# First loads of a mixture-of-experts kernel cut into halves, and the second chunk's weights queued without a wait

## What was changed

The first chunk's weights come by two DMAs, gate first and up second; the first halves of x's first and second block (columns 0 to 255 of 512) come by DMAs of their own, the one on ScalarE's queue and the other on SyncE's, and their other halves on ScalarE's queue. x's third block moves to SyncE's queue. SyncE no longer waits for x before it issues the second chunk's weights. The splits of the first weights and of the first x block follow these pieces, and TensorE's first passes are put in a new order: those of the first x block first, in the order in which their pieces are due. One warm-up matmul of nine is taken out.

```diff
@@ -32,7 +32,10 @@
 JOBS = 1 + TOP_K
 CHUNKS = JOBS * CPE
 ALL = BATCHES * CHUNKS
-WARM_UP = 9
+WARM_UP = 8
+
+
+FIRST = 256
 
 
 PLAIN = 2
@@ -168,6 +171,9 @@
         acc = [[bank(f"acc{k}_{t}") for t in range(HALVES)] for k in range(KT)]
 
         cond_in = sem("cond_in")
+        gate0_in = sem("gate0_in")
+        x00_in = sem("x00_in")
+        x10_in = sem("x10_in")
         x0_in = [[sem(f"x0_in{k}_{t}") for t in range(HALVES)] for k in range(KT)]
         x1_in = [sem(f"x1_in{t}") for t in range(HALVES)]
         gu_in = [sem(f"gu_in{i}") for i in range(WS)]
@@ -175,6 +181,9 @@
         g_in = [sem(f"g_in{i}") for i in range(GS)]
         small_in = sem("small_in")
         zeros_done = sem("zeros_done")
+        gate0h_done = sem("gate0h_done")
+        gate0l_done = sem("gate0l_done")
+        x00h_done = sem("x00h_done")
 
         top_done = sem("top_done")
         pick_found = sem("pick_found")
@@ -278,11 +287,13 @@
                     sp.wait_ge(mix_done, BATCHES * (q - GS + 1))
                 sp.dma_start(g[:, q % GS, :], mix[:, q, :]).then_inc(g_in[q % GS], 16)
 
-            load_gate_up(0, SHARED)
-            load_x0(1, 0)
+            sp.dma_start(gu_raw[:, 0, G0:G1 + 1, :].rearrange("p k n -> p (k n)"), w_gate_up[SHARED, 0][:, 2 * P:]
+                         ).then_inc(gate0_in, 16)
+            sp.dma_start(gu_raw[:, 0, U0:U1 + 1, :].rearrange("p k n -> p (k n)"), w_gate_up[SHARED, 0][:, 0:2 * P]
+                         ).then_inc(gu_in[0], 16)
+            sp.dma_start(xblock(0, 1, 0)[:, :FIRST], xT[0, 0, :, 1, :FIRST]).then_inc(x10_in, 16)
+            load_x0(0, 1)
             load_x0(1, 1)
-            for k in range(KT):
-                sp.wait_ge(x0_in[k][1], 16)
             load_gate_up(1, SHARED)
             load_down(0, SHARED)
             load_gate_up(2, SHARED)
@@ -471,14 +482,19 @@
                 act.activation(y[:, n, :], place[:], ACT.Identity, bias=bias_out[:, 0, n % KT:n % KT + 1]
                                ).then_inc(final_out, 1)
 
-            act.dma_start(xblock(0, 0, 0), xT[0, 0, :, 0, :]).then_inc(x0_in[0][0], 16)
-            act.dma_start(xblock(0, 0, 1), xT[0, 1, :, 0, :]).then_inc(x0_in[0][1], 16)
+            act.dma_start(xblock(0, 0, 0)[:, :FIRST], xT[0, 0, :, 0, :FIRST]).then_inc(x00_in, 16)
+            act.dma_start(xblock(0, 0, 0)[:, FIRST:], xT[0, 0, :, 0, FIRST:]).then_inc(x0_in[0][0], 16)
+            act.dma_start(xblock(0, 1, 0)[:, FIRST:], xT[0, 0, :, 1, FIRST:]).then_inc(x0_in[1][0], 16)
             act.dma_start(logits[:].rearrange("p b e -> p (b e)"),
                           cond.rearrange("b e -> (b e)").unsqueeze(0).to_broadcast([P, BATCHES * EXPERTS])
                           ).then_inc(cond_in, 16)
             act.wait_ge(zeros_done, 1)
             act.activation(table_scratch[:], zeros[:, 0:1], ACT.Exp)
-            split_x0(R1, 0, 0)
+            act.wait_ge(x00_in, 16)
+            act.copy(xb_high[0][:, R1, :FIRST], xblock(0, 0, 0)[:, :FIRST]).then_inc(x00h_done, 1)
+            act.wait_ge(x0_in[0][0], 16)
+            act.copy(xb_high[0][:, R1, FIRST:], xblock(0, 0, 0)[:, FIRST:]).then_inc(xbh_done, 1)
+            act.wait_ge(x10_in, 16)
             split_x0(R2, 1, 0)
             split_x0(X01, 0, 1)
             split_x0(R3, 1, 1)
@@ -753,9 +769,15 @@
                 dve.tensor_scalar(pick_safe[:], pick[:], float(EXPERTS - 1), None, ALU.min).then_inc(pick_done, 1)
 
             dve.memset(zeros[:], 0.0).then_inc(zeros_done, 1)
-            dve.wait_ge(gu_in[0], 16)
-            dve.tensor_copy(gu_high[:, 0, 0:4, :], gu_raw[:, 0, 0:4, :]).then_inc(guh_done, 1)
-            gate_up_low(0)
+            for first, landed, high_done, low_done in ((G0, gate0_in, gate0h_done, gate0l_done),
+                                                       (U0, gu_in[0], guh_done, gul_done)):
+                two = slice(first, first + 2)
+                dve.wait_ge(landed, 16)
+                dve.tensor_copy(gu_high[:, 0, two, :], gu_raw[:, 0, two, :]).then_inc(high_done, 1)
+                dve.wait_ge(high_done, 1)
+                dve.tensor_tensor(gu_low[:, 0, two, :], gu_raw[:, 0, two, :], gu_high[:, 0, two, :].bitcast(F32),
+                                  ALU.subtract).then_inc(low_done, 1)
+            dve.wait_ge(x00h_done, 1)
             split_x(0, R1, xblock(0, 0, 0))
             split_x(0, R2, xblock(0, 1, 0))
             dve.wait_ge(cond_in, 16)
@@ -865,24 +887,34 @@
                 pe.wait_ge(gul_done, c + 1)
 
             def first_half():
+                def one_pass(out, weights, block, v, place, columns=slice(0, TN), start=False, stop=False):
+                    return pe.matmul(out[:, columns], weights[:, 0, block, :], v[:, place, columns], start=start, stop=stop,
+                                     skip_group_check=True)
+
+                gate, up = bank_x, bank_y[0]
+                high, low = xb_high[0], xb_low[0]
+                pe.wait_ge(gate0h_done, 1)
+                pe.wait_ge(x00h_done, 1)
+                one_pass(gate, gu_high, G0, high, R1, slice(0, FIRST), start=True)
+                pe.wait_ge(xbh_done, 1)
+                one_pass(gate, gu_high, G0, high, R1, slice(FIRST, TN))
+                pe.wait_ge(gate0l_done, 1)
+                one_pass(gate, gu_low, G0, high, R1)
                 pe.wait_ge(guh_done, 1)
-                for n, place in enumerate((R1, R2)):
-                    pe.wait_ge(xbh_done, n + 1)
-                    for out, block in ((bank_x, (G0, G1)[n]), (bank_y[0], (U0, U1)[n])):
-                        pe.matmul(out[:], gu_high[:, 0, block, :], xb_high[0][:, place, :], start=n == 0, stop=False,
-                                  skip_group_check=True)
+                one_pass(up, gu_high, U0, high, R1, start=True)
                 pe.wait_ge(gul_done, 1)
-                for n, place in enumerate((R1, R2)):
-                    for out, block in ((bank_x, (G0, G1)[n]), (bank_y[0], (U0, U1)[n])):
-                        pe.matmul(out[:], gu_low[:, 0, block, :], xb_high[0][:, place, :], start=False, stop=False,
-                                  skip_group_check=True)
-                for n, place in enumerate((R1, R2)):
-                    pe.wait_ge(xbl_done, n + 1)
-                    for out, block in ((bank_x, (G0, G1)[n]), (bank_y[0], (U0, U1)[n])):
-                        ins = pe.matmul(out[:], gu_high[:, 0, block, :], xb_low[0][:, place, :], start=False, stop=n == 1,
-                                        skip_group_check=True)
-                        if n == 1:
-                            ins.then_inc(gate_done[0] if out is bank_x else up0_done, 1)
+                one_pass(up, gu_low, U0, high, R1)
+                pe.wait_ge(xbh_done, 2)
+                one_pass(gate, gu_high, G1, high, R2)
+                one_pass(gate, gu_low, G1, high, R2)
+                one_pass(up, gu_high, U1, high, R2)
+                one_pass(up, gu_low, U1, high, R2)
+                pe.wait_ge(xbl_done, 1)
+                one_pass(gate, gu_high, G0, low, R1)
+                one_pass(up, gu_high, U0, low, R1)
+                pe.wait_ge(xbl_done, 2)
+                one_pass(gate, gu_high, G1, low, R2, stop=True).then_inc(gate_done[0], 1)
+                one_pass(up, gu_high, U1, low, R2, stop=True).then_inc(up0_done, 1)
 
             def plain_half(c, t, gate, up, place0, place1, ready, up_done):
                 if c:
```

## The program it belongs to

```python
def _gemma_mlp(x, gate_w, up_w, down_w):
    g = jnp.einsum('bsh,hi->bsi', x, gate_w)
    u = jnp.einsum('bsh,hi->bsi', x, up_w)
    return jnp.einsum('bsi,ih->bsh', jax.nn.gelu(g, approximate=True) * u, down_w)
# x: 2 batches x 1024 tokens x 256 features, float32; 8 experts with 1024 inner columns, and a shared one
# each batch adds its two best experts (weighted) and the shared one:
x = x + sum_of_experts(x, cond_8, skill_gate, skill_up, skill_down) + _gemma_mlp(x, *shared)
x = x + lora_layer(x, cond_8)              # dense + 8 weighted rank-16 updates
x = x + masked_mixture(x, cond_8, ...)     # twice: 256 x 256 weights mixed from 8, times a mask
```

## The kernel as it stood

| what | value |
|---|---|
| median of 3 runs | 391.35 us (391.1 to 391.73) |
| profiled execution: own time, span | 391.07 us, 389.0 us |
| TensorE matmul, busy | 383.9 us (99%) |
| VectorE, busy | 318.8 us (82%) |
| ScalarE, busy | 259.0 us (67%) |
| GpSimd, busy | 83.2 us (21%) |
| granted TensorE clock, 0 to 8 us and after | 1.00 (the 2.4 GHz level) |
| first load of gate and up weights, issued, first use | 0.75 us, 4.46 us |
| x blocks on the ScalarE queue, 256 KB each, issue to landing (median) | 4.3 us |
| x blocks on the SyncE queue, 256 KB each, issue to landing (median) | 4.7 us |
| second chunk's gate and up weights, issued | 6.59 us |

### One profiled run, no edit

How to read it: one execution, slowest core, us unless ns; L and a number is a source line. 1 busy time by engine, 2 the same in 40 slices (tenths; PEclk the granted TensorE clock), 3 DMA queues, 4 the chain that set the end, 5 groups by cost and what they waited for, 6 DMA issues and landing times.

```text
span 389.0 us, 5879 instructions
## 1 busy us (share of the span) xinstructions
PE 383.9 (99%) x1721; PEld 317.3 (82%) x1721; DVE 318.8 (82%) x506; ACT 259.0 (67%) x471; POOL 83.2 (21%) x149
## 2 busy tenths in 40 slices
PE   7999999999999999999999999999999999999997
PEld 4888888888888888888888888888888888888886
DVE  4988898899899888888978888998897877877653
ACT  6777567767767766665677667567676666766454
POOL 0447112212311311221221122113111222110000
PEclk9999999999999999999999999999999999999999
DMA  5931212312312232231221113222111121100014
GB/s 193 336 107 55 70 40 77 98 44 68 101 50 67 74 104 67 82 96 42 71 79 42 40 45 101 74 67 74 49 40 43 46 63 48 52 14 27 2 54 162
DMA packets 19855, 28.83 MB, mean 74 GB/s; under 512 B 2672, under 2 KB 9456, under 8 KB 19824
## 3 DMA queue, kind: packets, MB, share of 16 engines
q1 hardware_dynamic: 19248, 27.73, 23.1%
q10 hardware_dynamic: 576, 0.73, 0.6%
HBM read 26.36 MB, written 2.10 MB: 73 GB/s over the span
## 4 chain that ended last, share of the span: by engine, by line
PE 98%; DMA 1%; ACT 0%; SPq 0%; DVE 0%; issue 0%
PE gate L856 12%; PE gate L855 12%; PE gate L854 12%; PE acc L855 11%; PE acc L856 11%; PE acc L854 11%; PE up_even L855 5%; PE up_even L856 5%; PE up_even L854 5%; PE up_odd L856 5%; PE up_odd L855 5%; PE up_odd L854 5%; DMA x<-xT 1%; PE up_even L949 0%; ACT xb_high L370 0%; PE gate L872 0%
## 5 line engine op out<-in xcount | busy, mean ns | idle before, releaser
L401 ACT ACTIVATE gelu<-gate 128x512 f32<-128x512 f32 x96 | 58.1, 606 | 54.3 <-PE gate L856 54.3
L345 POOL TENSOR_TENSOR gu_raw<-gu_raw 128x256 f32<-128x256 f32 x46 | 34.2, 744 | 254.0 <-DVE h_low L619 228.8
L854 PE MATMUL acc<-h_high,dn_high 128*128 128x512 f32 x192 | 74.9, 390 | 0.0
L855 PE MATMUL acc<-h_high,dn_low 128*128 128x512 f32 x192 | 74.8, 390 | 0.0
L856 PE MATMUL acc<-h_low,dn_high 128*128 128x512 f32 x192 | 74.7, 389 | 0.0
L854 PE MATMUL gate<-xb_high,gu_high 128*128 128x512 f32 x190 | 73.9, 389 | 0.0
L856 PE MATMUL gate<-xb_low,gu_high 128*128 128x512 f32 x190 | 73.9, 389 | 0.0
L855 PE MATMUL gate<-xb_high,gu_low 128*128 128x512 f32 x190 | 73.9, 389 | 0.0
L625 DVE TENSOR_TENSOR gate<-gate,t 128x512 f32<-128x512 f32 x46 | 32.2, 700 | 32.4 <-ACT p L433 32.4
L590 DVE TENSOR_TENSOR gu_low<-gu_raw,gu_high 128x896 fp32r<-128x896 f32 (+1 forms) x48 | 52.1, 1088 | 0.2
L386 ACT CAST gu_high<-gu_raw 128x896 fp32r<-128x896 f32 x46 | 44.2, 962 | 0.0
(11 more groups left out here) (161 smaller groups left out, 675.9 us busy)
## 6 DMA issues: line engine op xcount, KB each, us to landing
gu_raw<-w_gate_up SPq DMA_DIRECT2D x48, 256.0 KB, 2.7
dn_raw<-w_down SPq DMA_DIRECT2D x48, 128.0 KB, 2.0
g<-mix SPq DMA_DIRECT2D x16, 256.0 KB, 3.0
x<-xT SPq DMA_DIRECT2D x2, 512.0 KB, 6.4
outT<-y SPq DMA_DIRECT2D x4, 256.0 KB, 2.0
x<-xT ACTq DMA_DIRECT2D x2, 256.0 KB, 4.3
x<-xT SPq DMA_DIRECT2D x2, 256.0 KB, 4.7
m<-masks SPq DMA_DIRECT2D x1, 512.0 KB
```

The source lines that it names most:

```text
L345: step(pool.tensor_tensor(gu_raw[:, s, E1:E3 + 1, :], gu_raw[:, s, U1:G0 + 1, :], gu_raw[:, s, U0:U0 + 1, :].to_broadcast([P, 2, P]), ALU. ...
L401: act.activation(gelu[:, t, :], (bank_x, bank_z)[t][:], ACT.Gelu_apprx_tanh).then_inc(gelu_done[t], 1)
L854: pe.matmul(out, w_high, v_high, start=start, stop=False, skip_group_check=True)
L855: pe.matmul(out, w_low, v_high, start=False, stop=False, skip_group_check=True)
```

## Forecast, written ahead of the run

The prediction took TensorE's unbroken row of passes to set the end: 0.9 us gained, about 0.5 lost to a new wait and 0.2 to overlap, 0.2 us net, giving 391.15 us, range 390.3 to 391.9.

## On the chip

Run time went up by 0.57%.

The changed kernel takes 393.43 us (median of 8 runs, 392.96 to 394.64) against 391.37 us for the kernel before in the same comparison: ratio 1.0057, 95% interval 1.0045 to 1.007. It is slower by about 2 us. The profiled execution took 392.96 us, with a span of 391.1 us (before: 391.07 and 389.0 us). Four of the eight executions had a mean granted clock of 0.999 to 1.00 and took 392.96 to 393.29 us, the other four 0.991 to 0.996 and 393.57 to 394.64 us; the profiled one is of the first kind.

What follows compares the result with a forecast made beforehand.

Steps and rivals of the forecast that it cites:

- TensorE's unbroken row of passes: TensorE, after two early waits for x's high halves, the second ending at 6.47 us, runs without a wait to the end.
- the first half ends 0.9 us sooner: On TensorE, ten passes after 6.47 us become about eight after 6.0, at about 0.23 us each: some 0.9 us sooner.
- the second chunk is held by a chain: Passes at 11.59 us need the weights' low half, subtracted by 11.25 us behind hidden product, gelu, table load and x's copies.
- the new wait of TensorE is about 0.5 us: TensorE, sooner through the first half, waits anew for the second chunk's operands, losing about 0.5 us of the gain.
- x's last block comes no later: ScalarE's last copy needs x's last block, behind just as many bytes as before; gain there put at 0 to 0.4 us.
- GpSimd's sums, released earlier, take back up to 0.27 us: The sums may overlap VectorE's subtraction, taking 0.95 instead of 0.68 us beside them; counted as 0.2 us lost.
- The slower case that was named: x's last block lands 0.5 us later in smaller packets while sums stretch VectorE's early chain: about 392.3 us; slower 0.09.

## Afterwards

### Why the prediction was wrong

The main cause of the loss: SyncE no longer waits for x before it issues the second chunk's weights and the loads after them, and with these large transfers under way x's last block and the router's logits (8 KB) land late; both are on the critical chain, while the second chunk's weights were not. In the changed kernel ScalarE's last copy of x ended at 9.87 us instead of 7.46, VectorE's first work on the logits started at 8.79 us instead of 7.06, and the second chunk's passes started at 13.60 instead of 11.59 us: 2.01 us of the 2.1 us by which the span grew. With that wait alone put back, everything else of the change kept, the kernel took 391.71 us against 391.23 us for the kernel before in that comparison, ratio 1.0003 (0.9989 to 1.0017). With that wait alone taken out of the kernel before, it took 392.54 us, ratio 1.0024 (1.0009 to 1.0039).

Point by point:

- **That TensorE's unbroken row of passes sets the end** held. Nothing after 13.60 us made TensorE wait, and the shift there is the shift of the end.
- **That the first half ends 0.9 us sooner** was too much: its last pass started at 8.11 instead of 8.64 us, 0.53 us sooner. The second x block was expected at 5.3 us; its copy started at 5.72 us, against 5.80 before. What was won came from the two passes fewer that are left after this block.
- **That the second chunk is held by a chain through x's last copy, the exponentials, the table load, gelu, the hidden product and the subtraction** held, in both directions. With the wait back, the first half was 0.29 us sooner and the second chunk 0.08 us, and the time did not change; in the changed kernel the chain was 2.2 to 2.4 us late at each of its links (7.46 to 9.87 us, 8.04 to 10.28, 9.96 to 12.21, 10.57 to 12.81). What it left out is the logits, which the exponentials need as much as x's last copy. In the changed kernel the work on them ended at 9.23 us, 0.64 us ahead of that copy.
- **That the new wait of TensorE is about 0.5 us** was too little for the same reason: the two new waits took 1.47 + 0.55 = 2.02 us. The first ended with the low part of x's third block, which stands on VectorE behind the logits, the second with the low part of the second chunk's weights.
- **That x's last block comes no later, because just as many bytes stand ahead of it**, is the step that failed. It was put at a gain of 0 to 0.4 us; it was a loss of 2.4 us (the end of ScalarE's last copy). Being ahead in the queue did not protect it. Up to the time at which x was complete, 2022 KB had moved, some 0.7 MB more than x and the first weights, so bytes of later transfers moved ahead of its end; and between 5 and 7 us all transfers together made only 102 GB/s, though the engines were busy 62% of that time. With only two transfers of 512 KB behind x (one execution), the last copy started at 9.85 us and the rate was 114 GB/s; with one of 256 KB it started at 7.63 us. So low a rate is not needed for the delay, though: with the wait alone taken out of the kernel before, it was 187 GB/s in that stretch, and the last copy still started only at 8.21 us. The Trainium skill's page "DMA: Bandwidth & Descriptors", section "Queues, rings and completion order", says that completion is not in order for one issuing engine, since each transfer is split over up to 16 engines that run their own queues. No row here shows a later transfer of SyncE's queue complete ahead of x: the second chunk's weights, issued at 3.09 us, landed 6.8 us later, at about 9.9 us, behind x's last block (9.2 us). What the 0.7 MB show is that bytes of later transfers moved before an earlier one was complete.
- **That GpSimd's sums, released earlier, take back up to 0.27 us** did not happen in the changed kernel: its subtraction took 0.68 us, as before, though one of the sums ran beside it from 12.87 us on. With only the wait taken out it took 0.95 us, with the wait put back one load later 0.99 us, which is the size that was named. The price was read from a sum that ends at 11.48 + 0.98 = 12.46 us, before the slower subtraction starts at 12.71 us; beside that sum VectorE's operations from 11.17 and 11.77 us took 0.68 us each, and the slower subtraction ran beside two later sums (from 12.53 and 13.18 us). When an overlap costs is not settled.
- **The slower case that was named** had the right transfer, x's last block, but small packets as the reason and 0.5 us as the size. With the halves kept and the wait back, the last copy ended at 7.74 us against 7.46: the halves cost 0.28 us there.

What stays open. The missing wait alone does not give the whole loss: it put the start of the second chunk 1.36 us later, against 2.01 us in the changed kernel; by the ratios it is somewhat under half, but half of the changed kernel's executions also had a lower clock. The rest needs the halves as well, which with the wait kept cost nothing clear of the noise (391.71 us). Reading the traces: without the wait, x's last block was issued at 1.65 us in the old arrangement and at 2.60 us in the new one (two more transfers are issued ahead of it, at about 0.47 us each), and its copy started 6.6 us after its issue in both; that would account for 0.95 us of the 1.04 us between them. No run took this issue time alone, and the 6.6 us are not fixed: with x's third block moved to the other queue, the last block was issued at 2.14 us and its copy started near 7.9 us, 5.8 us later. That run's x was sooner, but the router's logits came only at 9.6 us, and the time was 394.25 us, with a lower clock in four of its five executions. Nor is it settled why the rate falls to about 100 GB/s. It is not the number of transfers alone: seven of 8 KB behind x made its last copy start at 8.16 us, but the time was 391.76 us, ratio 1.0008 (0.9997 to 1.0019), while two of 512 KB delayed that copy to 9.85 us.

### What to carry to other kernels

A wait that holds back loads which nobody needs yet can be worth having: putting this one back took the ratio to the kernel before from 1.0057 to 1.0003. Before taking one out, ask who needs the later data and when, and do not count an earlier place in the same queue as protection. Look at every input of the critical chain, the small ones too: the 8 KB of logits were late like the blocks of x, and with x in time they held the chain alone. And follow an earlier start to the next operand that the engine needs: here 0.3 us won in the first half was worth 0.08 us one chunk later, because the chain behind x's last block had no slack.

### What was not expected of the hardware

With large transfers queued behind x, the rate fell between 5 and 7 us to 102 GB/s in the changed kernel, where it was 370 GB/s just after (7 to 9.25 us), and to 114 GB/s with two large transfers behind x. It was 187 GB/s there with the wait alone taken out of the kernel before, so the depth of the fall differs, and its cause is open. And a wait of TensorE can cost more than its length: with x's third block on ScalarE's queue, TensorE waited 2.09 us, and its granted clock then fell from 1.00 to 0.50 (the 1.2 GHz level), with passes at 0.43 instead of 0.23 us until about 14 us. In the run with two large transfers behind x it waited 2.15 us, from 7.82 + 0.39 to 10.36 us, and the granted clock stayed at 1.00, so the length of the wait alone did not decide.
